# Vision tower on one core: expert stage with W2 stationary and weights spread through DRAM, attention scores over four quadrants, loops unrolled

### What is the reference?

```python
# attention (8 heads), without the layer norm ahead of it
q, k, v = (x @ Wq), (x @ Wk), (x @ Wv)              # [b, 64, 64, 8]
attn = sigmoid(einsum('bifh,bjfh->bijh', q, k) * 8.0)
out = relu(einsum('bijh,bjfh->bifh', attn, v) @ Wo)
...
# experts: top 2 of 8, weighted sum of all (weight 0 for the others)
w_full = one_hot(top2) * softmax(top2)               # [tokens, 8]
for e in range(8):
    h = gelu(xn @ W1[e] + b1[e])                     # 64 -> 128
    y = y + (h @ W2[e] + b2[e]) * w_full[..., e, None]   # 128 -> 64
```

### What does the change do?

All loops are unrolled in the program. In attention the two halves of the heads swap places for the second image of a tile, so that the score products of a pair of banks use all four 64x64 quadrants of the array; a bank then holds two tiles of one image, and the sigmoid of two banks is needed by each later product. In the expert stage W2 is stationary and the gelu output moves, two experts on the two halves of the partitions of one bank. The result has features on partitions, so the router's weights must stand in every partition: they are turned, stored to a scratch tensor in DRAM and loaded spread over 64 partitions (8 loads of 128 KB a chunk). b2 is a per-partition scalar of the weighing. GpSimd adds four products in three steps, and a product with `fold` (two identities) turns the sum back and adds the two halves; VectorE adds it to `h`. The router runs two chunks ahead instead of one.

```diff
 def all_chunks(eng, body, tail=2):
-    for c in (0, 1):
-        body(Chunk(c, c, c, False))
-    with eng.Fori(1, (CHUNKS - tail) // 2) as i:
-        for u in (0, 1):
-            body(Chunk(i * 2 + u, u, 2 + u, True))
-    for c in range(CHUNKS - tail, CHUNKS):
+    for c in range(CHUNKS):
         body(Chunk(c, c % 2, c, False))
...
+            def spread_weights(c):                      # SyncE
+                sp.wait_ge(wt_ready, c + 1)
+                sp.dma_start(wT_dram[c].rearrange("e (t n) -> (e t) n", t=CT), wtT[:, :]).then_inc(wt_stored, 16)
+                sp.wait_ge(wt_stored, 16 * (c + 1))
+                for k in range(PAIRS):
+                    if c >= 2:
+                        ring.wait_emptied(sp, Chunk(c - 2, c % 2, c - 2, False), "down", f"k{k}")
+                    for e2 in (0, 1):
+                        sp.dma_start(bw[64 * e2:64 * e2 + 64, c % 2, k, :], wT_dram[c, 2 * k + e2].partition_broadcast(D)
+                                     ).then_inc(bw_loaded[c % 2][k], 16)
...
-            def expert_sum(ck):                         # GpSimd, three additions of 1024, 512, 256 columns, then h
+            def expert_sum(ck, k):
                 y = prod[:, ck.u]
+                ring.wait_emptied(pool, ck, "down", f"k{k}")
+                if k > 1:
+                    pool.wait_ge(tree_step, ck.c * 3 + k - 1)
+                nc.gpsimd.tensor_tensor(y[:, 0, :], y[:, 0, :], y[:, k, :], ALU.add).then_inc(tree_step, 1)
             def moe_body(ck):
                 roots_of(ck.c + CHUNKS + 3, 1 - ck.u, 1 if has(ck, 3, 4) else 2)
-                if has(ck, -1):
-                    expert_sum(later(ck, -1))
+                expert_sum(ck, 1)
+                expert_sum(ck, 2)
...
+                expert_sum(ck, 3)
...
+            def add_experts(ck):                        # VectorE
+                dve.wait_ge(folded, ck.c + 1)
                 v.tensor_tensor(tiles_of(h, ck), tiles_of(h, ck), bank[7][:, 256:512].rearrange("p (t d) -> p t d", t=CT),
-                                ALU.add).then_inc(b2_added, 1)
+                                ALU.add).then_inc(moe_added, 1)
+            def weigh(ck, k):
+                dve.wait_ge(ring_full, ring.filled(ck, "down", f"k{k}"))
+                dve.wait_ge(bw_loaded[ck.u][k], 32 * (ck.c // 2 + 1))
+                v.scalar_tensor_tensor(out=prod[:, ck.u, k, :], in0=bank_of(ck, "down", f"k{k}")[:, :],
+                                       scalar=cols[:, 48 + k:49 + k], in1=bw[:, ck.u, k, :], op0=ALU.add, op1=ALU.mult
+                                       ).then_inc(dve_emptied, 1)
             def moe_body(ck):                           # VectorE; nxx is two chunks ahead
+                if has(ck, 1):
+                    router_turned(nx)
                 stats; weigh(ck, 0)
+                if has(ck, -1):
+                    add_experts(later(ck, -1))
+                if has(ck, 2):
+                    router(nxx, *range(0, 6))
                 weigh(ck, 1)
+                router(nxx, 6 to 12); scale; weigh(ck, 2); router(nxx, 13 to 17); weigh(ck, 3)
...
-                for t in range(CT):                     # TensorE, scores of attention
-                    ring.wait_free(pe, ck, "att", f"s{t}", wait_apart)
-                    bk = bank_of(ck, "att", f"s{t}")
-                    for b in (0, 1):
-                        at = P * t + S * b
-                        for e2 in (0, 1):
-                            half = slice(64 * e2, 64 * e2 + 64)
-                            last = fmm(bk[half, 256 * b:256 * b + 256], x32[half, ck.u, at:at + S],
-                                       qbuf[half, :, at:at + S])
-                    last.then_inc(ring_full, 1)
+                for pair in (0, 1):
+                    for t2 in (0, 1):
+                        for b in (0, 1):
+                            bk = bank_of(ck, "att", f"s{2 * pair + b}")
+                            at = P * (2 * pair + t2) + S * b
+                            for e2 in (0, 1):
+                                rows_, out_ = slice(64 * e2, 64 * e2 + 64), slice(64 * (e2 ^ b), 64 * (e2 ^ b) + 64)
+                                last = fmm(bk[out_, 256 * t2:256 * t2 + 256], x32[rows_, ck.u, at:at + S],
+                                           qbuf[rows_, :, at:at + S])
+                            if t2 == 1:
+                                last.then_inc(ring_full, 1)
                 for t in range(CT):                     # attention times values
-                    ring.wait_emptied(pe, ck, "att", f"s{t}")
+                    ring.wait_emptied(pe, ck, "att", f"s{2 * (t // 2) + 1}")
...
-            def moe_down(ck, t):                        # TensorE, second product of the experts
-                for e in range(E):
-                    last = fmm(bank_of(ck, "down", f"t{t}")[:, D * e:D * e + D], gbuf[:, ck.u, e, P * t:P * t + P],
-                               w2[:, e, :])
+            def moe_down(ck, k):
+                for e2 in (0, 1):
+                    last = fmm(bank_of(ck, "down", f"k{k}")[64 * e2:64 * e2 + 64, :], w2[:, 2 * k + e2, :],
+                               gbuf[:, ck.u, 2 * k + e2, :])
                 last.then_inc(ring_full, 1)
+            def moe_fold(ck):
+                pe.wait_ge(tree_step, ck.c * 3 + 3)
+                for t in range(CT):
+                    last = fmm(bank[7][:, 256 + D * t:256 + D * t + D], prod[:, ck.u, 0, P * t:P * t + P], fold)
+                last.then_inc(folded, 1)
             def moe_body(ck):                           # for k in 0..3: two moe_up of the next chunk, moe_down(ck, k)
+                    if k == 0 and more:
+                        moe_turn_weights(nx)
+                    if k == 1:
+                        if has(ck, 2):
+                            moe_router(later(ck, 2))
+                        if has(ck, -1):
+                            moe_fold(later(ck, -1))
```

More of the change, by code:

```diff
@@ L40 @@
 NMAPS = 7
+PAIRS = E // 2
 GROUP = 16
@@ L57 @@
 SEGS = list(SEG)
-POOL_CONSTS = 5 + E
+POOL_CONSTS = 4 + E
 FTOK_ONES = 1
@@ L189, in plan_ring @@
     for c in range(CHUNKS):
-        for t in range(CT):
+        for k in range(PAIRS):
             if c + 1 < CHUNKS:
-                ring.plan("up", c + 1, [(f"e{e}", "A") for e in (2 * t, 2 * t + 1)])
-            ring.plan("down", c, [(f"t{t}", "V")])
+                ring.plan("up", c + 1, [(f"e{e}", "A") for e in (2 * k, 2 * k + 1)])
+            ring.plan("down", c, [(f"k{k}", "V")])
     ring.plan("soft", 0, [("q", "V"), ("k", "A"), ("v", "V"), ("s", "V")])
@@ L264, in vit_tower @@
         w2 = sb("w2", [P, E, D])
-        b2blk = sb("b2blk", [CT * E, CT * D])
-        rows = sb("rows", [48, P])
-        cols = sb("cols", [P, 48])
+        rows = sb("rows", [52, P])
+        cols = sb("cols", [P, 52])
         b1c = sb("b1c", [P, E])
@@ L318, in vit_tower @@
         resid = sb("resid", [P, 2, CT, D])
-        lg = sb("lg", [P, 10, CT, E])
+        lg = sb("lg", [P, 8, CT, E])
+        expert_w = sb("expert_w", [P, 2, E, CT])
         top = sb("top", [P, 8, CT])
         iota = sb("iota", [P, CT, E])
-        wtT = sb("wtT", [CT * E, P])
-        prod = late.rearrange("p (u t e d) -> p u t e d", u=2, t=CT, e=E)
+        wtT = sb("wtT", [E * CT, P])
+        prod = late.rearrange("p (u k n) -> p u k n", u=2, k=PAIRS)
+        bw = stage[:, 0:2 * PAIRS * CN].rearrange("p (u k n) -> p u k n", u=2, k=PAIRS)
+        wT_dram = nc.dram_tensor("expert_weights", (CHUNKS, E, CN), F32, kind="Internal").ap()
         qk = sb("qk", [P, 2, 2, 256])
@@ L377, in vit_tower @@
         rt_done, rt_step, rt_tanh = sem("router_done"), sem("router_step"), sem("router_tanh")
-        wt_turned, wt_ready, b2_done, b2_added = (sem("weights_turned"), sem("weights_turned_copied"),
-                                                  sem("b2_done"), sem("b2_added"))
+        wt_turned, wt_ready, wt_stored = (sem("weights_turned"), sem("weights_turned_copied"),
+                                          sem("weights_stored"))
+        bw_loaded = [[sem(f"weights_spread{u}{k}") for k in range(PAIRS)] for u in range(2)]
+        folded = sem("experts_folded")
         tree_step, moe_added = sem("expert_sum_step"), sem("experts_added")
@@ L445, in vit_tower @@
             LATE_LOADS.append((rows[at + 1:at + 4:2, D:2 * D], by_place[2]))
-        LATE_LOADS += [(rows[40:48, :], f_b1), (wv1raw[:, :], s_Wv), (wl1[:, :], s_Wl)]
+        LATE_LOADS += [(rows[40:48, :], f_b1), (rows[48:52, :], f_b2.rearrange("(k e) d -> k (e d)", e=2)), (wv1raw[:, :], s_Wv), (wl1[:, :], s_Wl)]
         for q in (0, D):
@@ L468, in vit_tower @@
                 POOL_LOADS.append((bqk[e2 * D:e2 * D + D, k:k + 1], v.rearrange("(d a) -> d a", a=1)))
-        POOL_LOADS += [(b2blk[E * t:E * t + E, D * t:D * t + D], f_b2) for t in range(CT)]
         @block.sync
@@ L494, in _ @@
                     sp.dma_start(dst, src).then_inc(s_wf, 16)
+            def spread_weights(c):
```

(67 more changed lines are left out.)

87 lines of the change are left out of this document (30 added, 57 removed).

### What does the profiler show before the change?

The page is one execution under the profiler, slowest core; times in us unless marked ns, Lnnn a source line. Parts: engine busy times, 40 slices in busy tenths (PEclk is TensorE's granted clock), DMA queues, the critical chain, the costliest instruction groups (busy, mean ns, idle before and its releaser), DMA issues. The chain is left out here.

```text
span 792.3 us, 18608 instructions
## 1 busy us (share of the span) xinstructions
PE 660.6 (83%) x6111; PEld 452.4 (57%) x6111; DVE 472.6 (60%) x1533; ACT 356.7 (45%) x637; POOL 391.2 (49%) x526
## 2 busy tenths in 40 slices
PE   3899785999999969999999999787761457999997
PEld 1587653666666647777777878665540334233332
DVE  1223273555555653787878788788868675544542
ACT  1212052555555554555555555343432677444442
POOL 7000021122222341667676765855542883878776
PEclk9766578999999985999999999856565556999999
DMA  9540000000000000000000000000000000000001
GB/s 186 105 67 1 0 2 1 2 0 0 0 0 0 1 2 1 1 2 0 0 0 0 0 1 1 2 1 0 0 2 0 0 0 2 14 14 20 20 13 28
DMA packets 25216, 9.67 MB, mean 12 GB/s; under 512 B 23404, under 2 KB 24648, under 8 KB 25176
## 3 DMA queue, kind: packets, MB, share of 16 engines
q1 hardware_dynamic: 24312, 8.44, 5.7%
q0 software_dynamic: 864, 0.71, 0.6%
HBM read 7.05 MB, written 2.10 MB: 12 GB/s over the span
## 5 line engine op out<-in xcount | busy, mean ns | idle before, releaser
L1455 PEld LDWEIGHTS bank<-w,arena 128*128 128x128 f32 x1024 | 128.3, 199 | 7.5 <-issue 0.9
L1455 PE MATMUL bank<-w,arena 128*128 128x64 f32 x1024 | 127.5, 280 | 0.0
L802 ACT ACTIVATE arena<-bank,b1c,wscale 128x512 f32<-128x512 f32 x128 | 92.5, 774 | 49.7 <-PE bank L1455 49.4
L687 POOL TENSOR_TENSOR stage<-arena,gwb 128x512 f32<-128x512 f32 x64 | 79.8, 1270 | 31.5 <-ACT arena L912 22.5
L1455 PE MATMUL bank<-x,whi 128*128 128x512 f16 (+1 forms) x256 | 88.1, 392 | 4.7 <-ACT arena L802 4.7
L1119 DVE COPY arena<-bank 128x512 f32<-128x512 f32 x80 | 53.3, 686 | 60.4 <-PE bank L1455 58.9
L1455 PE MATMUL bank<-x,wlo 128*128 128x512 f16 (+1 forms) x256 | 87.7, 389 | 0.0
L521 POOL TENSOR_TENSOR rstd<-rstd,minus_half 128x4 f32<-128x4 f32 x80 | 84.6, 1058 | 6.3
L1592 PE MATMUL bank<-ident,xcat 128*128 128x128 f16 x256 | 31.6, 261 | 61.8 <-POOL xcat L567 61.8
L1375 DVE TENSOR_SCALAR arena<-bank,t 128x512 f32<-128x512 f32 x64 | 47.8, 750 | 57.7 <-PE bank L1455 57.6
L1111 DVE TENSOR_SCALAR xn<-h,mv,rstd 128x64 f32 (+3 forms) x192 | 67.1, 411 | 24.7 <-POOL rstd L521 20.9
(11 more groups left out here) (229 smaller groups left out, 1318.5 us busy)
## 6 DMA issues: line engine op xcount, KB each, us to landing
stage<-in_x_dram SPq DMA_DIRECT2D x8, 576.0 KB, 6.8
out_dram<-h SPq DMA_DIRECT2D x16, 128.0 KB, 2.0
arena<-in_L_ffn_W_dram SPq DMA_DIRECT2D x2, 256.0 KB
w<-in_L_ffn_W_dram POOLq DMA_DIRECT2D x1, 256.0 KB, 8.1
wo_a<-in_L_attn_Wo_dram SPq DMA_DIRECT2D x2, 128.0 KB, 9.7
arena<-in_L_ffn_W_dram SPq DMA_DIRECT2D x2, 128.0 KB
u2raw<-in_L_ffn_W_dram POOLq DMA_DIRECT2D x1, 128.0 KB, 5.6
arena<-in_L_attn_Wq_dram SPq DMA_DIRECT2D x1, 128.0 KB, 8.5
```

Of the source, the lines that this page charges most:

```text
L687: nc.gpsimd.tensor_tensor(h2w[:, ck.u, k, :].rearrange("p (b f) -> p b f", f=S), h2[:, ck.u, k, :].rearrange("p (b f) -> p b f", f=S), bc( ...
L802: nc.scalar.activation(gbuf[:, ck.u, e, :], bank_of(ck, "up", f"e{e}")[:, :], ACT.Gelu, bias=b1c[:, e:e + 1], scale=scale_of(wscale, "W1") ...
L1455: return mm(out, lhsT, rhs, start=start, stop=stop)
```

### How long did it take before?

| | |
|---|---|
| median of 3 runs | 793.8 us (790.8 to 796.03) |
| profiled execution, own time | 794.11 us |
| its span | 792.3 us |
| TensorE (PE) busy | 660.6 us, 83% |
| VectorE (DVE) | 472.6 us, 60% |
| GpSimd (POOL) | 391.2 us, 49% |
| ScalarE (ACT) | 356.7 us, 45% |
| DMA | 9.67 MB, 12 GB/s |

### Did it help?

Run time went up by 1.8%.

The changed kernel took 810.1 us (median of 4 runs, 806.0 to 811.6) beside 794.9 us for the kernel before; the ratio is 1.018, with a 95% interval of 1.012 to 1.025. The changed kernel is about 15 us slower, where 753 us was forecast. The profiled execution took 811.35 us, its span is 809.4 us.

The account below looks back on a forecast made before the run. Both changed stages were taken as bound by TensorE, with VectorE the expert stage's limit after the change. 794 - 26 (experts) - 13 (attention) - 2 (unrolled loops) = 753 us, range 727 to 790.

Parts of the forecast that it names:

- TensorE falls to 8 or 9 us a chunk: Expert stage: with W2 stationary in the second product, TensorE's work falls from about 12.3 to 8.0 or 9 us a chunk.
- VectorE is then the limit, at 10.7 us a chunk: Expert stage: VectorE's 9.7 us a chunk, 10.7 with gaps, becomes the limit; saved 1.6 us a chunk, 26 us.
- GpSimd's widest addition goes: Expert stage: the widest addition on GpSimd is no longer needed; no size of its own was given.
- The weights come by DMA off the path: Expert stage: weights load a chunk ahead, 1 MB each, off the path if they land within a chunk.
- Attention saves 13 us: Attention: scores fall from 3.67 to about 1.9 us, sigmoids give 1.0 back; saved 0.8 us a chunk, 13 us.
- The unrolled loops give 2 us: All loops: unrolling them may save 2 us over the whole kernel.
- The way to end slower: Expert stage: gaps cost TensorE its clock, 9 us a chunk become 14; kernel near 806 us; slower by over 1%: 0.10.

### Why was the prediction wrong?

**The main cause.** The new expert stage takes TensorE's work away but makes VectorE and TensorE wait for each other in every chunk, and TensorE, standing still for 3.5 us at a time, then runs at half its clock. An expert chunk went from 12.6 to 15.2 us, the stage from 211.1 to 239.6. With the old expert stage and all the rest of the change the kernel took 765.8 us, that stage 203.6; with the new one it took 810.1. The largest single piece is an order on GpSimd: the tokens that TensorE turns for a later chunk need a low part from GpSimd, and GpSimd made it after its second expert addition, which itself waits for VectorE's third weighing. Swapping the two brought a chunk to 13.6 us, the stage down by 18.9 us and the kernel to 786.4. Holding the clock up with five idle products a chunk (their results are overwritten), on top of the tokens being prepared earlier, brought it to 12.45 us and the kernel to 769.2.

**TensorE falls to 8 or 9 us a chunk.** Nearly right: in chunks at a clock of 0.93 TensorE was busy for 9.9 us, and in the changed kernel, at 0.84, for 11.8. It was no longer the full engine, and that bought nothing.

**VectorE is then the limit, at 10.7 us a chunk, so 1.6 us a chunk are saved.** This step failed. I took 9.7 us of busy time, put a microsecond on for gaps, and called the largest sum of an engine the length of a chunk. Two things were missing. The first is VectorE's own time: its busy time alone is 10.5 to 10.7 us, some 0.7 us of gaps between its steps come on top, and 1.2 us of waiting for TensorE to fold the experts' sum back. That is the 12.45 us of the best version, in which the tokens are prepared earlier and TensorE is filled, and it is no less than the 12.6 us of the old stage. The second is the waiting of the kernel as changed, where the chunk was 2.7 us longer still: TensorE's turn of the tokens waits for GpSimd and VectorE, and VectorE's copy of the turned weights and its addition of the folded sum wait for TensorE, a ring of hand-overs between engines that each go in order. With the hand-overs loosened and the weights stored and loaded for the first two chunks alone, 12.5 us a chunk remained, VectorE busy for 145.6 of 170 us. Whether another order could take away the 1.2 us for the folded sum wasn't tried; it would be worth some 19 us in 16 chunks, by estimate.

**GpSimd's widest addition goes.** It went, but three additions of 1.27 us came, each waiting for a weighing of VectorE. While one runs, a small step of VectorE can take as long: 1.25 us for a step on 4 columns beside 0.16 us for its neighbour. Such held steps are counted in VectorE's 10.7 us. They were there before the change too, and no run shows what the stage would take without them.

**The weights come by DMA off the path.** Right. VectorE never waited for them in the kernel as changed. With the weights turned later in the chunk and the tokens prepared earlier it did, for 19.5 us in 11 waits between 310 and 480 us.

**Attention saves 13 us.** Right, in the mechanism too: 14.4 us, by scores of 1.96 us instead of 3.67 and a new wait of 0.58 us for the sigmoids, where 1.0 had been put down for them.

**The unrolled loops give 2 us.** Too small: 6.5 us in the dense stage, where nothing but the loops changed. It was there to be read: a wait of 0.52 us for GpSimd ahead of the third dense product, in each chunk of the looped code. The kernel with the old expert stage also entered that stage 7.5 us faster, but that was TensorE's clock (the same 98 records in 13.65 us at 0.88 instead of 21.18 us at 0.55), and no run ties it to the loops.

**The way to end slower.** The forecast of 806 us for a falling clock, with a chance of 0.10, came near the 810 us measured. That it came so near is in part luck, since its mechanism was half of it: it let TensorE's own work grow to 14 us a chunk and fill it, and TensorE was busy for 11.8 of 15.2 us. The clock in the expert stage fell from 0.98 to 0.84. In the kernel with the tokens prepared earlier, chunks at 0.71 took 2.7 us longer than those at 0.93, with equal busy time on VectorE and nearly equal on ScalarE and GpSimd, and five idle products a chunk that held the clock up took 13 us off that stage. But filling TensorE while the hand-overs stayed gave back only 13 of the stage's 28.5 us (the kernel then took 791.9 us). This way should have had far more weight than 0.10, since relieving an engine that sits in a ring with others made idle time here before it saved any. The Trainium skill, TensorE: Matmul & The Clock Gate, Part 1, says that the clock gate goes by how busy the engine has been, and that a wait can let the clock fall back; this case's trace agrees, with pairs of products at 1.87 us after the standstill and 1.08 later in the chunk.

**The first stage, which the forecast left out.** From the start to the first sigmoid it took 10.1 us longer in the profiled execution, with nearly the same code, since TensorE ran at half speed there for longer (a group of 16 records took mostly 1.99 us before and mostly 3.67 us after). In the eight other kernels with unrolled loops it took 112.2 to 127.9 us, and 110.9 in the one profile with loops. So it varies by itself by more than those 10 us; whether unrolling adds to it stays open. The 15 us between the medians are therefore uncertain by several microseconds, and the expert stage, chunk by chunk, is the firmer measure.

### What carries over to other kernels?

Before counting the relief of the busiest engine as time, write down for one chunk who waits for whom in program order, all around the ring; if two in-order engines hand over to each other more than once a chunk, the chunk can be the length of that ring and not of the fullest engine, as it was here. Put work that another engine's next step needs ahead of work that itself waits, on every engine: one swapped line on GpSimd was worth 19 us here. And when a profile shows no engine full and TensorE's clock below 1, first look for its longest standstill: here it was paid for twice, once in waiting and once in clock.

### What did the runs show of the hardware that was not expected?

- The cost of TensorE's clock inside otherwise equal chunks: 12.33 us at 0.93 against 15.06 us at 0.71, with VectorE busy for 10.69 and 10.68 us. Added work made a stage shorter: 14 idle products a chunk took it from 239.6 to 226.6 us, at a clock of 1.00, and five a chunk took another version of it from 216.1 to 203.1 us.
- VectorE held by GpSimd: a TENSOR_SCALAR of 128x4 took 1.25 us beside a GpSimd addition of 1.26 us that ran at the same time, and 0.16 us just before. The Trainium skill, GPSIMD Engine Reference, section 1, has the two engines share their SBUF interfaces and names contention for some forms of VectorE instruction; the trace agrees as far as it shows the hold, and no run shows which form this step ran in. Not every step is held: beside another such addition, which began at 379.07, a TENSOR_REDUCE of 32 columns took its usual 0.19 us at 379.12, and the TENSOR_TENSOR behind it 1.05 us.
- The releaser that the profile infers can be a bystander: it named a VectorE step of the router for 3.52 us of TensorE's wait, and moving GpSimd's work, with that step unchanged, took the wait to 2.10 us and let it end 1.1 us before the step began.
- The first stage, with the same work, spread over 17 us between executions (110.9 to 127.9 us), and the same 16 records of a product took 1.99 us in one place and 3.67 us in another. Likewise at the entry of the old expert stage, the same 98 records took 21.18 us at a clock of 0.55 in one execution and 13.65 us at 0.88 in another.
- The granted clock can be missing from a profile: in the longest of these first stages (127.9 us) it reads 1.00 throughout, while each of the six groups of those 16 records that it holds takes 3.67 us, as at half speed. The records' own durations are the check.
